# Graph attention on one core: one-hot tiles made earlier on ScalarE, and one long scan cut in two

## The diff under test

ScalarE begins with five one-hot tiles instead of three before the loop over chunks, so that two more are made ahead of each chunk's exponentials; the place of the copy of the states in the run of tiles moves by one, from ahead of the fourth to ahead of the third. The scan over 4 heads x 5 x 65 elements becomes two scans over two heads each, one after the other, with the wait only after the second.

```diff
-            GB, LR, HB, LEAD = 3, 8, 4, 3
+            GB, LR, HB, LEAD, BEFORE = 3, 8, 4, 3, 2
...
-            SLOTS, HF = RUN + 1, EX + 1
+            SLOTS, HF, SCANS = RUN + 1, EX + 1, 2
...
-                    for n in range(LEAD):
+                    for n in range(LEAD + BEFORE):
                         hot_far(n)
...
-                        for i, n in enumerate(range(PICKS * (c + 1) + LEAD, min(PICKS * (c + 2) + LEAD, TURNS))):
-                            if i == 3 and c >= 0:
+                        for i, n in enumerate(range(PICKS * (c + 1) + LEAD + BEFORE, min(PICKS * (c + 2) + LEAD + BEFORE, TURNS))):
+                            if i == 2 and c >= 0:
                                 states(c)
                             hot_far(n)
...
-                        q.link(v.tensor_tensor_scan(sk.rearrange("p h f j -> p (h f j)"), ratio[:].rearrange("p h f j -> p (h f j)"), vals[:].rearrange("p h f j -> p (h f j)"), 0.0, ALU.mult, ALU.add))
+                        for h in range(0, HD, HD // SCANS):
+                            row = lambda x: x[:, h:h + HD // SCANS].rearrange("p h f j -> p (h f j)")
+                            last = v.tensor_tensor_scan(row(sk), row(ratio[:]), row(vals[:]), 0.0, ALU.mult, ALU.add)
+                        q.link(last)
```

## What the kernel has to compute

```python
h = (x_flat @ W_gat).reshape(M, HEADS, NUM_EXPERTS)          # 4 heads, 4 experts
a_src = (h * att_src).sum(-1)
a_dst = (h * att_dst).sum(-1)
e = jax.nn.leaky_relu(a_src[src] + a_dst[dst], negative_slope=0.2)
e_max = jax.ops.segment_max(e, dst, num_segments=M)
ee = jnp.exp(e - e_max[dst])
denom = jax.ops.segment_sum(ee, dst, num_segments=M)
alpha = ee / (denom[dst] + 1e-16)
msg = h[src] * alpha[:, :, None]
agg = jax.ops.segment_sum(msg, dst, num_segments=M).reshape(M, HEADS * NUM_EXPERTS) + b_gat
scores = _layernorm(agg, ln_gamma, ln_beta).reshape(M, HEADS, NUM_EXPERTS).mean(1)
```

## The kernel as it stood

| what | before |
|---|---|
| median of three, lowest to highest | 10021.46 us, 10001.08 to 10022.91 |
| profiled execution: its time, its span | 10007.16 us, 10005.0 us |
| mean granted TensorE clock | 0.892 |
| busy: TensorE matmul, VectorE, ScalarE, GpSimd | 8222.1, 6978.3, 4911.5, 5481.7 us |
| one-hot matmuls (L2964), 12,672: busy, mean, idle before | 1423.2 us, 276 ns, 124.6 us |
| gathers (L2947), 1,056: busy, idle before, of it issue | 1125.0 us, 342.6 us, 320.6 us |
| masking of the picks (L3041), 528: busy, idle before, waiting for TensorE | 338.5 us, 235.3 us, 235.3 us |

### Its profile

How to read it: one execution, slowest core, us unless ns; L and a number is a source line. 1 busy time by engine, 2 the same in 40 slices (tenths; PEclk the granted TensorE clock), 3 DMA queues, 4 the chain that set the end, 5 groups by cost and what they waited for, 6 DMA issues and landing times. The chain is left out here.

```text
span 10005.0 us, 189781 instructions
## 1 busy us (share of the span) xinstructions
PE 8222.1 (82%) x78468; PEld 4998.6 (50%) x78468; DVE 6978.3 (70%) x9737; ACT 4911.5 (49%) x10985; POOL 5481.7 (55%) x5413
## 2 busy tenths in 40 slices
PE   4899899989999999477788888886667689999937
PEld 2666566656666665322222222223332478888832
DVE  7898888840000677678999999996454678888852
ACT  5333444444444444233687777784333345555522
POOL 0077777777777100173566666676334067777630
PEclk7999899999998999588899999997767599999966
DMA  5000100010001000100000000000100023222210
GB/s 183 23 24 25 58 27 25 26 38 23 24 23 37 31 23 5 35 2 1 3 2 2 2 2 2 2 2 2 1 1 1 12 43 53 47 52 49 47 49 9
DMA packets 275848, 254.23 MB, mean 25 GB/s; under 512 B 202983, under 2 KB 259111, under 8 KB 269290
## 3 DMA queue, kind: packets, MB, share of 16 engines
q1 hardware_dynamic: 101898, 223.62, 7.1%
q0 software_dynamic: 173088, 18.48, 3.2%
HBM read 180.86 MB, written 60.86 MB: 24 GB/s over the span
## 5 line engine op out<-in xcount | busy, mean ns | idle before, releaser
L2507 POOL DMA_INDIRECT sorted<-by_row_rows,r_pos x2112 | 2078.4, 984 | 2189.2 <-ACT e_xt L1354 1106.1
L2661 POOL DMA_INDIRECT sorted<-r_rows,r_pos x2112 | 2135.2, 1011 | 1150.9 <-issue 643.2
L2180 DVE TENSOR_TENSOR a_top<-bank,a_k 128x2048 f32<-128x2048 f32 x896 | 1972.5, 2278 | 8.5 <-ACT a_qs L2235 6.9
L2964 PE MATMUL bank<-g_parts,g_hot 128*128 128x256 bf16 x12672 | 1423.2, 276 | 124.6 <-issue 106.0
L2964 PEld LDWEIGHTS bank<-g_parts,g_hot 128*128 128x128 bf16 x12672 | 1254.7, 99 | 293.0 <-issue 114.0
L2947 POOL DMA_INDIRECT g_g<-table,g_el x1056 | 1125.0, 1065 | 342.6 <-issue 320.6
L2382 PE MATMUL bank<-a_top,sc_pick_row 128*32 128x512 f32 x7168 | 954.6, 616 | 305.6 <-DVE a_top L2180 290.0
L2622 DVE TENSOR_TENSOR_SCAN r_work<-r_hit,r_base 128x528 f32<-128x528 bf16 (+4 forms) x1028 | 1073.2, 1044 | 33.6
L615 PE MATMUL bank<-f_space,f_proj 128*128 128x512 f32 x2048 | 987.6, 610 | 90.4 <-ACT f_space L752 82.5
L847 DVE TENSOR_TENSOR f_qa<-f_qa,bank 128x512 f32<-128x512 f32 x128 | 82.2, 683 | 1360.6 <-PE bank L624 1145.6
L2228 ACT ACTIVATE a_over<-a_k,a_qs 128x64 f32<-128x64 f32 x4096 | 1021.3, 337 | 0.0
(11 more groups left out here) (591 smaller groups left out, 12009.4 us busy)
## 6 DMA issues: line engine op xcount, KB each, us to landing
f_wm<-folded SPq DMA_DIRECT2D x16, 4608.0 KB
sorted<-r_rows,r_pos POOLq DMA_INDIRECT x2112
sorted<-by_row_rows,r_pos POOLq DMA_INDIRECT x2112, 2.1
g_near<-near SPq DMA_DIRECT2D x264, 128.0 KB, 3.2
states<-g_st SPq DMA_DIRECT2D x33, 768.0 KB, 3.7
g_g<-table,g_el POOLq DMA_INDIRECT x1056
fp_raw<-t_modes SPq DMA_DIRECT2D x4, 2304.0 KB, 15.3
folded<-fp_turned SPq DMA_DIRECT2D x16, 576.0 KB, 9.3
```

Of the source, the lines that this page charges most:

```text
L2180: v.tensor_tensor(top[:, n % RD].rearrange("p q (h s) -> p q h s", s=S), q, kk, ALU.max).then_inc(top_done, 1)
L2507: p.indirect_dma_start(out=self.dst, out_offset=bass.IndirectOffsetOnAxis(ap=self.idx[:, k:k + 1], axis=0), in_=self.rows[:, k, :], in_off ...
L2661: p.indirect_dma_start(out=self.dst, out_offset=bass.IndirectOffsetOnAxis(ap=self.pos[:, at:at + 1], axis=0), in_=self.rows[:, part % 2, a ...
L2964: last = pe.matmul(out, hot[:, n % HB, k, j * P:(j + 1) * P], parts[:, k, s].rearrange("p f i -> p (f i)"), start=(k == 0 and s == 0), sto ...
```

## Forecast, written ahead of the run

The prediction took TensorE (163 us to gain) and GpSimd (99 us, moved by up to 41 by the split) as limits, with 5 us for the second scan. It expected 125 us less between them: 9895 us, range 9855 to 9945.

## On the chip

The edit saved 1.2% of the run time.

The changed kernel takes 9914.54 us (median of five, 9907.49 to 9927.26), against 10022.91 us before (five runs, 10001.08 to 10030.6). The ratio is 0.9882, with a 95% interval of 0.9871 to 0.9894: about 1.2% faster. The forecast was 9895 us, with a range of 9855 to 9945.

A forecast was written before the change was run, and what follows sets the result against it.

The forecast's parts named there:

- The main cause: TensorE idles 3.31 us a chunk for a one-hot tile behind ScalarE's exponentials; two more tiles ahead should end this wait.
- That the buffers and VectorE would allow it: Four hot buffers allow earlier tiles once TensorE finishes the turn four before; VectorE waits about 2 us in a late turn.
- The feared slow case: Extra tiles wait on TensorE before the exponentials, VectorE waits for these: 1.2 us a chunk, about 10060 us; slower: 0.03.
- TensorE's limit: Eight back-to-back turns of 5.24 us take 41.9 us, about 5.1 us a chunk below the kernel before, 163 us in all.
- That GpSimd would not follow: GpSimd's gathers cannot keep TensorE's pace: 33 chunks need about 1,443 us, 43.7 each.
- The split scan: One gather slipping between the scan's halves saves up to 1.25 us of GpSimd a chunk, 41 us in all.
- Its own cost: The second scan instruction costs VectorE roughly 0.15 us, 5 us in all, mostly in slack.
- The sum: Earlier tiles and split scan together save 125 us, between the limits of GpSimd and TensorE.
- GpSimd's limit: Gathers could end near 9476 and the last scan near 9490 us instead of 9589, saving 99 us.

## Afterwards

### Why the prediction was right, and which terms were off

**The main cause.** TensorE waited 3.31 us in every chunk for a one-hot tile that ScalarE, in its own order, could begin only after the chunk's exponentials, which had to wait for VectorE. Making two more tiles ahead of the exponentials removes this wait. With the earlier tiles alone the kernel ran at 0.9915 of the time before (0.9898 to 0.9931), and the stage fell from 1556.8 to 1472.4 us. With the split scan alone it ran at 1.0008 (0.9994 to 1.0023). The whole change ran at 0.9882 (0.9871 to 0.9894), and its stage took 1437.5 us. What is left of the stage is GpSimd's: its gathers follow one another without any wait for a buffer from 8058.8 to 9482.4 us (the last starts at 9481.4 and takes 0.94), and the last scan ends 13.9 us later.

**That the buffers and VectorE would allow it** was right. The four hot buffers were enough, though not without waiting. The feared slow case was that the extra tiles wait for TensorE in front of the exponentials and hold these up. Its first half did occur: ScalarE's waits for TensorE to finish with a buffer grew from 120.1 to 229.9 us. The second half did not: in all 33 chunks ScalarE still sat idle before the exponentials until VectorE had finished the differences, 284.1 us in all against 564.2 before. In a late chunk it waited 2.73 us for TensorE, finished its last tile ahead at 8790.58 us, and then sat idle for 10.44 us. The waits in the stage, of the kernel before and of the changed one (us in total, times, longest):

```profile
ACT g_ratio L2991 <- DVE g_r L3104: 564.2, 33, 23.0
...
ACT g_apart L2976 <- PE bank L2964: 120.1, 57, 7.6
```

```profile
ACT g_ratio L2991 <- DVE g_r L3104: 284.1, 33, 27.8
ACT g_apart L2976 <- PE bank L2964: 229.9, 90, 6.1
```

**TensorE's limit** was put at 41.9 us a chunk, and that is what chunks measured while GpSimd kept up. But its worth was put at 163 us, and this step failed in size: with a quarter of the gathers removed, the stage fell by 144 us (1556.8 to 1412.8). I had read one chunk of 47.06 us and multiplied it. Between the 33 chunks before lie 32 distances, of which 19 were 47.1 us, 12 were 45.4 us, and the last 40.2 us. These two chunks of the kernel before show both kinds, in the timeline of TensorE and in the windows' view (length, busy time by engine, granted clock, DMA share, GB/s):

```profile
8756.53 42.08 PE L2964 MATMUL bank<-g_parts,g_hot 128*128 128x256 bf16 x384 [3.31 <-issue]
8801.92 43.75 PE L2964 MATMUL bank<-g_parts,g_hot 128*128 128x256 bf16 x384 [3.31 <-issue]
```

```profile
8755.00:8800.00 45.00, 42.08 (x384) 37.50 (x384) 38.03 (x58) 25.18 (x39) 34.94 (x34) 1.00 0.27 51
8801.00:8848.00 47.00, 43.75 (x384) 38.36 (x384) 38.52 (x59) 25.52 (x39) 36.64 (x35) 0.96 0.28 49
```

The same gap of 3.31 us was followed in one chunk by 42.08 us of matmuls at full clock, and in the other by 43.75 us at a mean granted clock of 0.96. So the gap cost 3.3 us always and another 1.67 us only in some chunks. In the slower chunk the granted clock was 0.50, the lower of its two levels (1.2 GHz), from 8803.0 to 8805.5 us, soon after TensorE's work resumed, and 1.00 (2.4 GHz) from 8806 to 8845 us. This part of the gap's cost went too: the one-hot matmuls were busy 1423.2 us before and 1389.1 us after.

**That GpSimd would not follow** was right, and it was the term that kept the forecast from being too high. The forecast for the earlier tiles with the long scan was 99 us less; 84.4 us were measured, because the gathers needed 1457.6 us from first to last start instead of the 1,443 I had subtracted out. That number took the gathers' own time as fixed, and it is not: with the earlier tiles alone a gather met the long scan in 32 chunks, where before one did in 26, and the gathers were busy 1137.1 us against 1125.0. While GpSimd was the limit, the chunks took 44.2 us and not the 43.7 that I had read as its mean over the kernel before.

**The split scan** was forecast to save up to 41 us by letting one more gather in per chunk; it saved 34.9 us of the stage (1472.4 to 1437.5). Its mechanism is shown by the two runs with fewer gathers: there it changed the stage by 0.5 us. Its own cost was smaller than the 0.15 us assumed, for which I gave no source: both halves together take 2.91 us, one long scan 2.87. A scan of 260 elements (L3101) takes 0.70 us, which with the 2.87 us for 1300 gives an estimate of 0.16 us that does not depend on the length; most of this does not show, since each half takes 1.50 us and they overlap.

**The sum** was put at 125 us, as a middle between GpSimd's limit and TensorE's; the stage gave 119.3 us. No middle was needed: the stage of the changed kernel is GpSimd's gathers and 13.9 us behind them, from start to end, and TensorE's pace in the first 13 chunks only used up GpSimd's lead. Worked out as GpSimd's limit alone, the forecast's own terms give 99 + 41 - 5 = 135 us. These terms were 15.7 us too high, since the gathers' time was put 14.6 us too low and the split's worth 6.1 us too high, against 5 us for the second scan that did not show. The choice of 125 us had no row behind it, so it is luck that it took off 10 of these 15.7. The forecast of 9895 us lies 20 us under the median of 9914.54, and the range held it. Of these 20 us, 5.7 are the stage's; about 10.9 come from outside it, as the median of the whole kernel fell by 108.4 us only.

**What held the gathers.** In the kernel before, these lines stand around the held gather, which began at 8851.06 us and took 2.62 us:

```profile
8847.32 2.70 DVE L3111 TENSOR_TENSOR g_vals<-g_g,g_vals 128x1024 f32<-128x1024 f32 x1
...
8847.90 2.85 POOL L2947 DMA_INDIRECT g_g<-table,g_el  x1 [0.30 <-issue]
...
8850.06 2.87 DVE L3112 TENSOR_TENSOR_SCAN g_scanned<-g_ratio,g_vals 128x1300 f32<-128x1300 f32 x1
...
8853.71 1.27 DVE L3041 TENSOR_TENSOR g_prod<-bank,g_mask 128x512 f32<-128x512 f32 x2
8853.98 0.95 POOL L2947 DMA_INDIRECT g_g<-table,g_el  x1 [0.30 <-issue]
```

The gather began 1.00 us into the long scan and ended 0.75 us after it (8851.06 + 2.62 = 8853.68 against 8850.06 + 2.87 = 8852.93 us). The 250 gathers that began during the masking of the picks (L3041), which reads one of its two operands from PSUM, took 0.94 to 0.96 us. The Trainium skill says in "SBUF — State Buffer", section "Who interferes with whom", that a VectorE instruction with two SBUF inputs contends with a GpSimd instruction that reads SBUF, and that one with at most one SBUF input does not, outside certain modes. The trace agrees: the gather reads its row numbers from SBUF (`g_el`), the multiplication (L3111) and the scan have both inputs in SBUF and hold a gather to 2.85 and 2.62 us, and L3041 holds none.

### What to carry to other kernels

Where an engine with much idle time delays the bottleneck, look at what stands in front of the late instruction in its own list; work whose inputs are already there belongs ahead of a wait for another engine, as far as the buffers allow. Before the gain is summed, ask which engine is next: here GpSimd, with 22 us of spare waiting in a whole stage, set the pace from the 14th chunk on. A change that gives nothing alone (the split, 1.0008) can be worth 35 us once another change has moved the limit to the engine that it helps.

### What the runs showed of the hardware that I had not expected

Two long VectorE instructions, both with both inputs in SBUF, hold a GpSimd gather that begins during them: in the run before, the 28 that began during the multiplication of 2.70 us (L3111) ended some 0.73 us after it, and the 26 that began during the long scan some 0.75 us after that. Length alone does not do it: the 243 that began during a reduction of 1.22 us with one input (L3045) took 0.94 or 0.95 us. A cut without any wait between the two halves is enough for a gather to get in: the two scans of 650 elements show in the timeline as one block of 2.91 us, and two gathers of 1.27 and 1.10 us stand beside them. Gaps of the same length in TensorE's work cost different amounts: after 3.31 us idle, a chunk's matmuls took 42.08 or 43.75 us, with the mean granted clock at 1.00 or 0.96. In the stretch from 6850 to 7300 us, whose instructions the change does not touch, the granted clock was 0.63 in the profiled runs of the whole change and of the tiles alone, 0.68 and 0.71 in the two with fewer gathers, and 0.71 in the run before and in that with the split alone. In the two at 0.63 the stage began at 8058.8 and 8053.8 us, in the other four between 8025.1 and 8032.4; what decides the clock there stays open.
